# AdaLN transformer block: GpSimd's power for the reciprocal deviations, in-place PSUM shift, later modulation columns

**Trace summary.** One profiled execution on the slowest core, in us unless ns is written; L12 is line 12 of the kernel. 1 busy time (PEld: TensorE's weight loads), 2 busy tenths in 40 slices (PEclk: granted clock), 3 DMA queues, 4 the chain that ended last, 5 costly groups with the idle time before them and its releaser, 6 DMA issues.

```text
span 214.7 us, 3633 instructions; the slowest of 8 cores (209.9 to 214.7 us)
## 1 busy us (share of the span) xinstructions
PE 196.3 (91%) x1196; PEld 170.2 (79%) x1196; DVE 155.3 (72%) x301; ACT 139.3 (65%) x303; POOL 126.3 (59%) x76
## 2 busy tenths in 40 slices
PE   7399899897999998999999999997989999599994
PEld 2157678696998987997988899765889989499993
DVE  2679699869976699678667978577875579933544
ACT  3472687985798988868878778867465465344230
POOL 0066538874989998987769930006359499366000
PEclk9889999999999999999999999999999999979999
DMA  6999920898003004019200000000503537200001
GB/s 144 275 310 332 303 97 3 216 319 288 12 0 101 0 6 191 0 31 280 86 3 0 2 3 0 0 3 0 221 0 105 198 140 246 91 34 0 3 0 49
DMA packets 6498, 21.96 MB, mean 102 GB/s; under 512 B 848, under 2 KB 1360, under 8 KB 6480
## 3 DMA queue, kind: packets, MB, share of 16 engines
q1 hardware_dynamic: 6480, 21.73, 31.7%
HBM read 21.46 MB, written 0.26 MB: 101 GB/s over the span
## 4 chain that ended last, share of the span: by engine, by line
PE 45%; DVE 16%; DMA 13%; POOL 9%; issue 6%; ACT 6%; SPq 3%; ACTq 0%; DVEq 0%; POOLq 0%
PE PS L377 12%; PE PS L378 11%; PE PS L379 11%; DMA raw_v<-wv 7%; DMA raw_d<-wd 6%; PE PS L454 5%; POOL gu_lo L1108 4%; PE PS L440 3%; DVE sinx L905 3%; DVE sinx L904 2%; POOL rot_f L1135 2%; ACT prob L678 2%; POOL rot_lo L1108 2%; PE PS L575 2%; DVE o_lo L887 1%
## 5 line engine op out<-in xcount | busy, mean ns | idle before, releaser
L1108 POOL TENSOR_TENSOR gu_lo<-raw_gu,gu_hi 128x768 fp32r<-128x768 f32 x16 | 31.2, 1966 | 22.9 <-ACT gu_hi L612 22.9
L1108 POOL TENSOR_TENSOR rot_lo<-rot_f,rot_hi 128x768 fp32r<-128x768 f32 x14 | 25.8, 1843 | 16.8 <-ACT rot_hi L612 16.8
L1135 POOL TENSOR_TENSOR rot_f<-cosx,sinx 128x768 f32<-128x768 f32 x14 | 28.9, 2063 | 3.8 <-DVE sinx L905 3.7
L678 ACT ACTIVATE prob<-PS,negmax 128x512 f32<-128x512 f32 (+1 forms) x32 | 18.4, 578 | 14.6 <-DVE negmax L912 14.5
L901 DVE TENSOR_TENSOR cosx<-PS,rope_sb 128x768 f32<-128x768 f32 x16 | 15.3, 957 | 14.6 <-PE PS L379 14.4
L1108 POOL TENSOR_TENSOR qk_lo<-raw_qk,qk_hi 128x512 fp32r<-128x512 f32 x16 | 21.8, 1362 | 2.6 <-ACT qk_hi L612 2.5
L1045 DVE TENSOR_TENSOR hv<-PS,sil 128x384 f32<-128x384 f32 x16 | 8.8, 554 | 19.5 <-PE PS L379 17.1
L377 PE MATMUL PS<-h_hi,qk_hi 128*128 128x512 f32 (+1 forms) x64 | 22.0, 344 | 0.6 <-DVE sinx L905 0.4
L454 PE MATMUL PS<-probT,vals 128*128 128x256 f32 (+3 forms) x120 | 20.2, 311 | 2.5 <-ACT prob L678 2.5
L377 PE MATMUL PS<-gu_hi,h_hi 128*128 128x384 f32 x64 | 22.3, 348 | 0.1
L1108 POOL TENSOR_TENSOR d_lo<-raw_d,d_hi 128x768 fp32r<-128x768 f32 x8 | 14.7, 1839 | 12.7 <-ACT d_hi L612 12.7
(11 more groups left out here) (123 smaller groups left out, 579.6 us busy)
## 6 DMA issues: line engine op xcount, KB each, us to landing
raw_gu<-wgu SPq DMA_DIRECT2D x8, 768.0 KB, 6.9
raw_qk<-wqk SPq DMA_DIRECT2D x8, 512.0 KB, 5.0
raw_d<-wd SPq DMA_DIRECT2D x8, 384.0 KB, 6.1
raw_v<-wv SPq DMA_DIRECT2D x4, 512.0 KB, 10.4
raw_o<-wo SPq DMA_DIRECT2D x4, 512.0 KB, 10.5
wcols_sb<-wcols SPq DMA_DIRECT2D x2, 512.0 KB, 9.3
rope_sb<-rope SPq DMA_DIRECT2D x1, 768.0 KB, 13.6
xn<-x SPq DMA_DIRECT2D x2, 256.0 KB, 4.2
```

Of the source, the lines that this page charges most:

```text
L678: nc.scalar.activation(prob[:, t, 0:KEYS[t]], PS[:, BK_S[t], 0:KEYS[t]], ACT.Exp, bias=negmax[:, m % 2, t:t + 1], scale=-1.0, accum_out=ro ...
L1108: return nc.gpsimd.tensor_tensor(dst, src, hi.bitcast(F32), ALU.subtract)
L1135: nc.gpsimd.tensor_tensor(rot_f[:, :], cosx[:, :], sinx[:, :], ALU.add).then_inc(rotated, 1)
```

**Old kernel.**

| what | us |
| --- | --- |
| median of 3 runs (lowest, highest) | 215.26 (215.12, 216.01) |
| span of the profiled execution (slowest core) | 214.7 |
| TensorE matmul busy | 196.3 (91%) |
| VectorE busy | 155.3 (72%) |
| ScalarE busy | 139.3 (65%) |
| GpSimd busy | 126.3 (59%) |
| TensorE busy in 70 to 135 us | 63.07 of 65 |

**Computes.**

```python
mod = (silu(c) @ wmod).reshape(4, 6, 1, 256)
sa, ca, ga, sb, cb, gb = mod[:, 0], ..., mod[:, 5]      # ga, gb: magnitude at least 0.25
h = layernorm(x) * (1 + ca) + sa
x = x + ga * attention(h)          # q, k, v, rotary, causal softmax, output projection
h = layernorm(x) * (1 + cb) + sb
x = x + gb * experts(h)            # router softmax, top 8 of 32, silu(h@wg)*(h@wu) @ wd, weighted
# layernorm(x) = (x - mean) / sqrt(var + 1e-5)
```

**Patch.** Six things are done together. The reciprocal deviations of both norms are made by GpSimd (variance plus epsilon, then to the power of -0.5) and no longer by ScalarE's square root and VectorE's reciprocal; GpSimd does the second norm's two before it goes on to the low parts of the third expert group. ScalarE loads silu's table at the start and ahead of the second norm, and the square root's nowhere. The turned tokens are shifted and scaled in place in PSUM, in two neighbouring banks for a half, and h_hi and h_lo are made from there; the tile h_f goes. The four columns of the second modulation are computed one each in turns 5, 7, 9 and 11 of the head loop, and no longer in the head, with one product tile of their own. Their weights are loaded behind the first two groups of output weights. The second half of x is loaded ahead of c.

```diff
                 H - 5: [("d", 0, 0)]}
+COLUMN_TURNS = {5: 4, 7: 5, 9: 6, 11: 7}
 NORM_TURNS = [("gu", 2, 0), ("gu", 2, 1)]
...
 BK_T = [5, 4]
-BK_H = [[2, 4], [3, 5]]
+BK_H = [[2, 3], [4, 5]]
 BK_ROWS = 0
...
         epsilon = sb("epsilon", [P, 1])
+        minus_half = sb("minus_half", [P, 1])
+        var_eps = sb("var_eps", [P, TB])
         idle = sb("idle", [P, T], BF16)
...
         xn = ab("xn", [P, TB, M])
-        h_f = ab("h_f", [P, C, T])
         h_hi = ab("h_hi", [P, C, T], F32R)
...
         c_silu = ab("c_silu", [P, C, P])
+        product = ab("product", [P, M])
         wcols_sb = ab("wcols_sb", [P, 2, 2 * C, M])
...
         rot_lo = ab("rot_lo", [P, 2, T + Q], F32R)
-        product = [cosx[:, q * M:(q + 1) * M] for q in range(3)] + [sinx[:, 0:M]]
         negmax = ab("negmax", [P, 2, QT])
...
         PS = ctx.enter_context(nc.psum_tensor("PS", [P, 8, T], F32))
+        def turned_h(half):
+            return PS[:, BK_H[half][0]:BK_H[half][1] + 1, 0:Q]
...
         var_ready = sem("var_ready")
-        std_ready = sem("std_ready")
+        var_padded = sem("var_padded")
+        rstd_ready = sem("rstd_ready")
         normed = sem("normed")
...
             sp.dma_start(xn[:, 0:2, :], x[:, 0:2, :]).then_inc(ld_x[0], 16)
+            sp.dma_start(xn[:, 2:4, :], x[:, 2:4, :]).then_inc(ld_x[1], 16)
             sp.dma_start(c_both[:, :], c_rows).then_inc(ld_c, 16)
-            sp.dma_start(xn[:, 2:4, :], x[:, 2:4, :]).then_inc(ld_x[1], 16)
             sp.dma_start(wcols_sb[:, 0], wcols[:, 0]).then_inc(ld_mod[0], 16)
...
             load_qk(0)
-            sp.dma_start(wcols_sb[:, 1], wcols[:, 1]).then_inc(ld_mod[1], 16)
             sp.dma_start(rope_sb[:, :, :], rope).then_inc(ld_rope, 16)
...
             load_o(1)
+            sp.dma_start(wcols_sb[:, 1], wcols[:, 1]).then_inc(ld_mod[1], 16)
             sp.dma_start(wrows_sb[:, :, :], wrows).then_inc(ld_gates, 16)
...
-            def deviation(n, std, variance):
-                act.wait_ge(var_ready, n)
-                nc.scalar.activation(std, variance, ACT.Sqrt, bias=epsilon[:, :]).then_inc(std_ready, 1)
             act.wait_ge(ones_set, 1)
-            load_table(0, ACT.Sqrt)
-            for half in range(2):
-                blocks = slice(2 * half, 2 * half + 2)
-                deviation(half + 1, rstd[:, blocks], meanvar[:, blocks, 1])
+            load_table(0, ACT.Silu)
             act.wait_ge(ld_c, 16)
...
                 act.wait_ge(h_turned, half + 1)
-                shift_scale(h_f[:, 1, tok], PS[:, BK_H[half][1], 0:Q], 0, 1).then_inc(h_act, 1)
+                shift_scale(PS[:, BK_H[half][1], 0:Q], PS[:, BK_H[half][1], 0:Q], 0, 1).then_inc(h_act, 1)
                 if half == 1:
...
                 act.wait_ge(h_dve, half + 1)
-                copy(h_hi[:, :, tok], h_f[:, :, tok]).then_inc(hhi_done, 1)
+                copy(h_hi[:, :, tok], turned_h(half)).then_inc(hhi_done, 1)
             split_qk(1)
...
             last_high(0)
-            load_table(2, ACT.Sqrt)
+            load_table(2, ACT.Silu)
             last_high(1)
...
                 tok = slice(t * P, (t + 1) * P)
-                deviation(3 + t, rstd2[:, t:t + 1], meanvar2[:, t, 1:2])
                 if t == 0:
...
                         split_expert(*turn)
-                else:
-                    load_table(3, ACT.Silu)
                 act.wait_ge(cols_ready, 4 * C)
...
-            def inverse_deviation(n, dst):
-                dve.wait_ge(std_ready, n)
-                settle(nc.vector.reciprocal(dst, dst))
             def norm(half):
+                dve.wait_ge(rstd_ready, half + 1)
                 for j in range(2 * half, 2 * half + 2):
...
             nc.vector.memset(epsilon[:, :], EPS)
+            nc.vector.memset(minus_half[:, :], -0.5)
             nc.vector.memset(ones[:, :], 1.0).then_inc(ones_set, 1)
...
-            def mod_columns(n):
+            def mod_column(o):
+                n, q = divmod(o, 2 * C)
                 dve.wait_ge(ld_mod[n], 16)
                 dve.wait_ge(silu_c, 1)
-                for q in range(2 * C):
-                    o = 2 * C * n + q
-                    reach(dve, cols_ready, o - 2 * C + 1)
-                    nc.vector.tensor_tensor_reduce(product[q], c_row[:, :], wcols_sb[:, n, q, :], 1.0, float(q >= C),
-                                                   ALU.mult, ALU.add, mod[:, o:o + 1]).then_inc(cols_ready, 1)
-                dve.wait_ge(cols_ready, 2 * C * (n + 1))
+                reach(dve, cols_ready, o)
+                nc.vector.tensor_tensor_reduce(product[:, :], c_row[:, :], wcols_sb[:, n, q, :], 1.0, float(q >= C),
+                                               ALU.mult, ALU.add, mod[:, o:o + 1]).then_inc(cols_ready, 1)
             def shifted_tokens(half):
-                tok = slice(half * Q, (half + 1) * Q)
                 dve.wait_ge(h_turned, half + 1)
-                nc.vector.tensor_scalar(h_f[:, 0, tok], PS[:, BK_H[half][0], 0:Q], mod[:, C:C + 1], mod[:, 0:1],
+                nc.vector.tensor_scalar(PS[:, BK_H[half][0], 0:Q], PS[:, BK_H[half][0], 0:Q], mod[:, C:C + 1], mod[:, 0:1],
                                         ALU.mult, ALU.add).then_inc(h_dve, 1)
...
                 dve.wait_ge(hhi_done, half + 1)
-                nc.vector.tensor_tensor(h_lo[:, :, tok], h_f[:, :, tok], h_hi[:, :, tok].bitcast(F32),
+                nc.vector.tensor_tensor(h_lo[:, :, tok], turned_h(half), h_hi[:, :, tok].bitcast(F32),
                                         ALU.subtract).then_inc(hlo_done[half], 1)
...
                 moments(half)
-            for half in range(2):
-                inverse_deviation(half + 1, rstd[:, 2 * half:2 * half + 2])
                 norm(half)
-            mod_columns(0)
+            for o in range(2 * C):
+                mod_column(o)
+            dve.wait_ge(cols_ready, 2 * C)
             for half in range(2):
...
                 low_tokens(half)
-            mod_columns(1)
...
                     low_v(*VALUE_TURNS[j - 1])
+                if j in COLUMN_TURNS:
+                    mod_column(COLUMN_TURNS[j])
                 if j + 2 == H - 1:
...
             def norm2(t):
-                inverse_deviation(3 + t, rstd2[:, t:t + 1])
+                dve.wait_ge(rstd_ready, 3 + t)
                 nc.vector.tensor_scalar(x1n[:, t, :], x1[:, t, :], meanvar2[:, t, 0:1], rstd2[:, t:t + 1],
...
+            def inverse_deviation(n, dst, variance):
+                blocks = variance.shape[-1]
+                padded = var_eps[:, 0:blocks]
+                pool.wait_ge(var_ready, n)
+                nc.gpsimd.tensor_tensor(padded, variance, epsilon[:, :].to_broadcast([P, blocks]),
+                                        ALU.add).then_inc(var_padded, 1)
+                pool.wait_ge(var_padded, n)
+                nc.gpsimd.tensor_tensor(dst, padded, minus_half[:, :].to_broadcast([P, blocks]),
+                                        ALU.pow).then_inc(rstd_ready, 1)
+            pool.wait_ge(ones_set, 1)
+            for half in range(2):
+                blocks = slice(2 * half, 2 * half + 2)
+                inverse_deviation(half + 1, rstd[:, blocks], meanvar[:, blocks, 1])
             for c in range(C):
...
                     low_expert(*turn)
+            for t in range(QT):
+                inverse_deviation(3 + t, rstd2[:, t:t + 1], meanvar2[:, t, 1:2])
             for turn in NORM_TURNS + STEP_TURNS:
...
```

**Estimate beforehand.** The prediction saw the time set in three stretches: the head's two chains (ScalarE, VectorE), the head loop and the second norm. -1.6 + 0.4 + 0.2 = -1.0 us gave 214.3 us, between 212.6 and 215.8.

**Effect.** New time over old: 1.032, so slower.

| | before | after |
| --- | --- | --- |
| median of 4 runs, us | 215.19 | 222.56 |
| ratio (95% interval) | | 1.032 (1.0266 to 1.0373) |
| profiled span, slowest core, us | 214.7 | 220.0 |
| head: first row maximum starts, median of the cores, us | 28.91 | 28.80 |
| loop: rope product of head 8 to that of head 15, by core, us | 50.55 to 50.64 | 54.45 to 54.51 on three cores, 55.93 to 55.97 on five |

The kernel is 3.2% slower where 0.5% faster was forecast. The intervals are differences of start times in the traces of the two profiled executions.

The account below looks back on a forecast made before the run.

Parts of the forecast that it names:

- the columns' term of the sum: Head loop: four modulation columns return, about 0.5 us each alone, more beside GpSimd; charged 0.1 us each, +0.4.
- an existing operation's 2.00 us: v_lo on VectorE, whose 2.00 us the forecast took to show that operations take longer beside GpSimd.
- way to slower: Each loop column takes 1.5 us, delaying its turn 0.7 (+2.8); GpSimd's power costs 0.5 more twice; about 217.0 us; slower 0.15.
- The head: Wait for the first score: raw_v 1.6 us earlier by load order, projection and rope about 1.1 earlier; -1.6 us.
- the path: Head, VectorE: h_lo from PSUM nearer 0.7 than 1.6 us, columns gone, so projection and rope about 1.1 us earlier.
- The second norm: Variance to x1n: two GpSimd operations take 0.8 us for 0.6; gu_lo holds the second x1n 1.71 as before; +0.2.

**Why the prediction was wrong.**

**The main cause: the four columns in the head loop, held up by GpSimd.** The prediction charged them 0.4 us in all, 0.1 each. They cost 3.9 us on every core of the changed kernel (54.5 for 50.6 us from the rope product of head 8 to that of head 15), and 5.4 on the five of eight cores whose clock dipped behind them. A column is one product with a row sum, 0.42 us where GpSimd is idle. In the loop it took 1.73, 2.06, 1.72 and 1.71 us, because each began while GpSimd was inside an operation of about 2 us and ended 0.28 us behind it. TensorE shows where the time went: it stood idle ahead of four products of probabilities and values, for 0.8, 2.4, 0.9 and 0.9 us, where the kernel before had one such wait in that stretch, of 1.0. Two runs close this from both sides. With silu(c) read from PSUM and the columns in the same turns, each column took 0.41 us beside the same GpSimd work, the interval was 50.2 us, and the kernel stood at 1.0013 (0.9964 to 1.0062) of before. With only the columns moved, on the kernel before, it was 1.0212 (1.0149 to 1.0275). The Trainium skill says the same of the two engines (GPSIMD Engine Reference, "Key points"): GpSimd shares its SBUF interfaces with VectorE, and they contend when VectorE's instruction has two SBUF inputs or uses a two-port mode. The traces agree, with up to 2.06 us for both inputs in SBUF and 0.41 for one in PSUM.

**The step that failed: the columns' term of the sum, +0.4 us forecast, +3.9 to +5.4 measured.** Here the mechanism was known and its size was wrong. The forecast named the stretching, with an existing operation's 2.00 us as its sign, and then priced a column at 0.5 us against 0.66 us of idle time. Its way to slower, given a chance of 0.15, was the right one: 1.5 us a column, 0.7 over the idle time in each turn, +2.8. Even that was low (1.5 less 0.66 is 0.84, and its terms add up to 217.7 us and not the 217.0 that it gave): the columns took 1.7 to 2.1. In turn 7 (a turn is the loop's work on one head) the column stands behind v_lo, itself 2.00 us long, and the two kept VectorE for 3.9 us up to the row maximum, so nothing of the idle time was left. The trace before had two numbers that were overlooked. One of the same columns, begun in the head inside a GpSimd operation, took 1.50 us there. And GpSimd was busy for 48 of 65 us of the loop, so that an operation put in at random would meet it about three times in four (an estimate); these met it four times in four.

**The clock was left out.** In turn 7 to 8 TensorE stood idle for 2.36 us; on five cores part of the next 6 us then ran at 1.2 GHz (a mean of 0.72), and these took 1.5 us longer than the three that had the same stall and kept 2.4 GHz. The same happened behind the second norm, where TensorE's wait for the second norm operand grew from 0.97 to 1.75 us: from the first norm operand to the router's maximum 7.0 us became 7.6 on three cores and about 9 on five. In the kernel before no core dipped in either place. The extra 1.5 us is shown as a difference between cores of one execution; what brings the dip is not shown. In the loop it came on 14 of the 20 profiled cores that had the 2.4 us stall at full clock, and on none of the 32 without that stall. Behind the second norm it came on two cores also where only the columns were moved and the wait was as before, so there the longer wait is not needed for it.

**The head: -1.6 us forecast, about -0.1 measured** (the median first row maximum at 28.80 and not 28.91 us). Parts of it came true: h_lo took 0.69 us from PSUM for 1.5 to 1.7 from SBUF, the columns left VectorE's queue ahead of the rope product, and on the slowest core the second value weights were split 1.4 us earlier. What failed is the path: the forecast had the tokens' h_lo hold the first projection. Ahead of that projection stand twelve matmuls on idle data, meant to fill a wait for the tokens, in part at the lower clock. In both kernels, on all cores, the first real matmul starts straight behind them, at 15.6 us before and 16.1 after (medians), while the first h_lo is ready at 14.8 and 14.4; the second cost TensorE at most 0.05 us even before. From there to the first row maximum the change did gain: 12.7 to 14.1 us before became 12.6 to 12.7, as the second value group no longer waits for its load, which it did on six of eight cores. The later end of the fillers took most of that back. A cost was overlooked as well: with one product tile each of the head's columns waits for the one before, and they start 0.60 us apart and no longer 0.35. With six fillers for twelve the first row maximum came 1.6 us earlier, both in the changed kernel and in the one with its columns in the head.

**The second norm: +0.2 forecast, +0.95 measured without a dip of the clock.** Variance to norm operand went from 0.63 to 1.01 us: the power alone takes 0.56 for one element a partition, the addition 0.19, with two handovers. This is paid twice, once for each half, and the second norm operand, still held by GpSimd's gu_lo as forecast, takes 1.88 us for 1.71. With its columns back in the head the kernel kept this loss, gained about 0.35 us in the loop interval, and came out at 1.0025 (0.999 to 1.0059) of before: no difference that can be told.

**The sum.** On the median core of the profiled executions the head gave -0.1 us, the loop +5.4, the way to the router +2.3, and the expert steps about -1.0, as four of eight cores had a dip of the clock there before (at about 187 us) and none after. The median span grew by 6.4 us.

**What to carry to other kernels.**

Price an operation that VectorE takes over by where its inputs lie and by what GpSimd does at that moment: with both in SBUF it cost what was left of GpSimd's instruction and 0.28 us, here up to 2.06 us for 0.42 us of work, and one input in PSUM removed that. The second norm operand, which reads a single large tile from SBUF, was held too, 1.88 us for 0.41. Filling matmuls ahead of a wait have to be resized when the wait gets shorter, or they are the wait; look in the trace at what the first real matmul starts behind before its inputs are made faster. A stall of 2.4 us in a loop that TensorE bounds can cost more than its length, by the clock behind it: 1.5 us more on five of eight cores here.

**What the runs showed of the hardware.**

- Stretched by GpSimd, the columns ended 0.28 to 0.29 us behind the end of GpSimd's instruction, all four on all eight cores: gu_lo to 89.93 us, the column to 90.21. The second norm operand ended 0.15 us behind. So a column's cost depended on when it began, not on its 256 elements.
- GpSimd's power took 0.56 us for one element a partition, and 0.70 for two.
- TensorE's clock dipped on five of eight cores behind the same stall of 2.4 us, on three it did not.
- A granted clock of 0.81, steady from 19 to 182 us, on two cores of each die, which is neither 1.2 nor 2.4 GHz. It was seen in the changed kernel with six filling matmuls for twelve; cores with a mean clock near 0.85 also came in 2 of 13 executions of the kernel before. The Trainium skill (TensorE: Matmul & The Clock Gate, "Seeing it yourself") tells of a peak-current limiter that holds a whole die at 13/16, which is 0.8125, once three of its cores run dense matmuls. The ratio agrees with the trace; the extent does not, as here two cores of a die had it and the other two kept 2.4 GHz in that stretch but for dips of a few us.
